# The weighted sum of a 32-wide-head attention, with the values as the loaded operand in four column groups

## The chip, the cores and the metric

The kernel runs on one core of one Trainium2 chip. The metric is the device time of one execution in microseconds (us); the time before is 2815.6 us, the median of three runs (2811.52 to 2818.94). Engines are called as in the profile: PE is TensorE's matmul, PEld its weight load, DVE is VectorE, ACT is ScalarE, POOL is GpSimd, SP is SyncE.

## The reference, cut to what matters

The program is a two-layer network on x of shape (2, 256, 512). Each of six sublayers adds to x: a causal cross attention, a gated delta rule, a mixture of 64 experts, a latent attention over 4096 keys, a self attention and a ternary feed-forward. The change touches the first and the fifth. They have 16 heads of width 32 and 256 queries against 256 keys for each of two batches (the first keeps only 256 of the 4096 context rows, since the mask is causal):

```python
# sublayer 1, q = layernorm(x), kv = ctx @ Wkv_expand.T
scores = jnp.einsum('bhqd,bhkd->bhqk', qh, kh) * inv_sqrt_d
scores = jnp.where(causal, scores, jnp.finfo(scores.dtype).min)
attn = jax.nn.softmax(scores, axis=-1)
out = jnp.einsum('bhqk,bhkd->bhqd', attn, vh)
return out.transpose(0, 2, 1, 3).reshape(b, sq, H) @ Wout.T

# sublayer 5
scores = jnp.einsum('bsnh,btnh->bnst', k, q) / math.sqrt(HEAD_SIZE)
scores = jnp.triu(scores) + -10000.0 * jnp.tril(ones, k=-1)
attn = jax.nn.softmax(scores, axis=2)
out = jnp.einsum('bnkq,bknh->bqnh', attn, v)
return out.reshape(b, s, NUM_HEADS * HEAD_SIZE) @ Wo + bo
```

All arithmetic in these two sublayers is float32.

## The kernel before, in words

The stages of the program run one after the other: the engines meet between stages. Both attentions are one function, `attention_stage`, called with the tag l0x for the cross attention and l1a for the self attention; tiles carry these tags in the profile. Inside it every engine has a program of its own, written out by hand, and semaphores tie them together.

A *unit* is one head of one batch (32 units), a *quad* four units: four heads that fill the 128 partitions of one chunk of 128 features, in one batch (8 quads, counted Q). There are two query tiles and two key tiles of 128. In l0x the block of late keys and early queries is masked and left out, so a unit has 3 blocks of 128x128; in l1a it has all 4.

The stage first projects keys, values and queries (L289, L297, L305), then runs this pipeline:

- `scores(Q)` (L323): eight matmuls for a quad, four heads side by side, each in its own 32 rows of PE. They fill four PSUM banks, so the next quad's scores wait for `s_free`, which DVE gives when it has read all four.
- DVE reads each unit's scores once, writes them to `E` and the row's negated maximum to `nmax` (`maxima`, L466). In l1a it first zeroes the masked triangle in PSUM for the four units (`masked`, L456).
- ACT takes the exponential in place (`exps`, L412, two instructions a unit).
- PE transposes the 3 or 4 blocks of the unit into PSUM (`transposes`, L330), and ACT, or DVE for the second unit of a quad, copies them to `ET` in SBUF (`copies`, L419 and L483). There are three `ET` tiles.
- `weighted(U)` (L346): each 128x128 block of transposed weights is loaded into PE, and 33 columns stream against it: the head's 32 values and a column of ones, whose result is the row's sum.
- `normalise(Q)` on DVE: the reciprocal of the 8 sums of a partition (L473), and one multiply of the quad's result into `O` (L475).

On PE the order is a loop over steps s: scores of a quad every fourth step, the transposes of unit s - 2 (`T_LAG`), the weighted sum of unit s - 3 (`AV_LAG`). ACT's order is: exponentials of unit s, copy of unit s - 2. When all scores are read, PE turns `O` back into features by queries (`turned`, L354, 16 transposes, with four copies by ACT, L423), and multiplies by the output weights (`projected`, L360, 16 matmuls of 512 columns). DVE adds the result to x (L500, in l1a also the bias, L503).

A float32 matmul is two LDWEIGHTS and two MATMUL instructions in the trace, a transpose one of each.

Of the kernel before, what the change touches and what calls it, by code (L numbers as in the profile page):

```python
# [13 lines left out]
P = 128  # L14
# [155 lines left out]
def attention_stage(nc, g, tag, wq, wk, wv, wo, kvT, kv_dram, bias, masked_score, prefetch=None):  # L170


    H, HD = 16, 32
    SCALE = HD ** -0.5
    KC = kvT.shape[1]
    KT = SEQ // P
# [3 lines left out]
    DEEP = 8  # L180
    NET = 3
    T_LAG, AV_LAG = 2, 3
    ON_DVE = 1
    BIG = 3e38
    drop = masked_score < -1e30
    blocks = [(k, t) for k in range(KT) for t in range(KT) if k <= t or not drop]
# [10 lines left out]
    with ExitStack() as ctx:  # L197
# [3 lines left out]
        qT, kT = m.sb("qT", [P, DC, TOK]), m.sb("kT", [P, DC, TOK])  # L201
        v = m.sb("v", [P, NT, H, HD + 1])
        O, OT = m.sb("O", [P, NT, D]), m.sb("OT", [P, DC, TOK])
        keep = m.sb("keep", [P, P])
# [3 lines left out]
        nmax = m.sb("nmax", [P, DEEP, KT])  # L208
        rtotal = m.sb("rtotal", [P, QUAD, KT])
        if bias:  # L210
# [18 lines left out]
        inverted = m.sem("inverted")  # L229
        ot_ready, ot_copied = m.sem("ot_ready"), m.sem("ot_copied")  # L230
        y_ready, y_added = m.sem("y_ready"), m.sem("y_added")
# [29 lines left out]
        @block.gpsimd  # L261
        def _(pool):

            pool.memset(keep[:, :], 1.0).then_inc(masks, 1)
            pool.memset(fill[:, :, :], 0.0).then_inc(masks, 1)
            pool.wait_ge(masks, 2)
            pool.affine_select(out=keep[:, :], in_=keep[:, :], compare_op=ALU.is_ge, fill=0.0, base=0,
                               pattern=[[-1, P]], channel_multiplier=1).then_inc(masks, 1)
            pool.affine_select(out=fill[:, :, :], in_=fill[:, :, :], compare_op=ALU.is_ge,
                               fill=masked_score if drop else masked_score / SCALE, base=0,  # L270
                               pattern=[[P, KT], [-1, SEQ]], channel_multiplier=1).then_inc(masks, 1)
            pool.memset(v[:, :, :, HD:HD + 1], 1.0).then_inc(masks, 1)

        @block.tensor
        def _(pe):
# [51 lines left out]
            def transposes(U):  # L327
                pe.wait_ge(e_ready, U + 1)
                for x, (k, t) in enumerate(blocks):
                    last = nc.tensor.transpose(ETp[U % 2][:, x, :], E[U % DEEP][:, t, k * P:(k + 1) * P], g.ident[:, :])  # L330
                last.then_inc(et_ready, 1)

            def weighted(U):

                Q, j = U // QUAD, U % QUAD
                i, b = Q // BATCH, Q % BATCH
                if j == 0 and Q >= 2:
                    pe.wait_ge(av_out, Q - 1)
                if j == ON_DVE:
                    pe.wait_ge(et_dve, copies_before(U, True))  # L340
                else:
                    pe.wait_ge(et_act, copies_before(U, False))
# [8 lines left out]
            def turned(c):  # L351
                pe.wait_ge(av_out, BATCH * (c + 1))
                for t in range(NT):
                    last = nc.tensor.transpose(OTp[c][:, t * P:(t + 1) * P], O[:, t, c * P:(c + 1) * P], g.ident[:, :])  # L354
                last.then_inc(ot_ready, 1)

            def projected(cs):
                for t in range(NT):
# [24 lines left out]
        @block.scalar  # L383
        def _(act):
# [3 lines left out]
            for n in range(3 * DC):  # L388
# [26 lines left out]
            def copies(U):  # L415
                act.wait_ge(et_ready, U + 1)
                if U >= NET:
                    act.wait_ge(av_ready, U - NET + 1)
                nc.scalar.copy(ET[U % NET][:, :, :], ETp[U % 2]).then_inc(et_act, 1)  # L419

            def keep_turned(c):
                act.wait_ge(ot_ready, c + 1)
                nc.scalar.copy(OT[:, c, :], OTp[c][:, :]).then_inc(ot_copied, 1)  # L423

            for s in range(UNITS + T_LAG):
                if s < UNITS:
                    exps(s)
                if s == UNITS:
                    for c in range(DC - 2):
                        keep_turned(c)  # L430
                if s >= T_LAG and (s - T_LAG) % QUAD != ON_DVE:
                    copies(s - T_LAG)
            for c in range(DC - 2, DC):
                keep_turned(c)

        @block.vector
        def _(dve):
            V = nc.vector
# [31 lines left out]
            def normalise(Q):  # L470
                i, b = Q // BATCH, Q % BATCH
                dve.wait_ge(av_ready, (Q + 1) * QUAD)
                V.reciprocal(rtotal[:, :, :], AV[Q % 2][:, :, :, HD]).then_inc(inverted, 1)  # L473
                dve.wait_ge(inverted, Q + 1)
                V.tensor_tensor(O[:, b * KT:(b + 1) * KT, i * P:(i + 1) * P].rearrange("p t (j n) -> p j t n", j=QUAD),  # L475
                                AV[Q % 2][:, :, :, 0:HD], rtotal[:, :, :].unsqueeze(3).broadcast_to((P, QUAD, KT, HD)),
                                ALU.mult).then_inc(av_out, 1)

            def copies(U):
                dve.wait_ge(et_ready, U + 1)  # L480
                if U >= NET:
                    dve.wait_ge(av_ready, U - NET + 1)
# [2414 lines left out]
```

## The time and the profile before

| | us |
|---|---|
| median of three runs | 2815.6 |
| lowest, highest | 2811.52, 2818.94 |
| the profiled execution's own time | 2818.34 |
| its span, first to last instruction | 2816.6 |
| PE, PEld busy | 2542.5, 1871.3 |
| DVE, ACT, POOL busy | 1756.4, 1221.8, 1114.1 |
| mean clock granted to TensorE | 0.906 of full speed |

The profile page gives busy time per engine, the span in 40 slices of some 70 us, and the costliest groups. The two attention stages are short pieces of the span: l0x lies in the first two slices and l1a near slices 37 to 39. The rows that matter are therefore taken from the trace in narrow windows. Times in them are microseconds from the span's start. A row of the timeline has its start, how long the merged instructions last, engine, line, operation, names, shapes and count; what stands in brackets is how long the engine was idle before it and what released it.

### The profile page before, as it was taken

The page shows a single profiled execution, that of the slowest core. Times are in us where ns is not written, and L with a number is a line of the kernel's source. Part 1 is how long each engine was busy: PE and PEld are TensorE (multiplying, and loading weights), DVE is VectorE, ACT ScalarE, POOL GpSimd, SP SyncE. Part 2 cuts the span into 40 slices and gives each one's busy share as a digit, 9 for nine tenths or more (in the row PEclk, how much of TensorE's full clock was granted, in tenths as well). Part 3 has the DMA queues.
Part 4 walks back from the last instruction along what each step waited for, and adds up shares of the span by engine and source line. Part 5 has one row for each costly group of instructions (what it writes and reads, how often), then busy time and mean ns, then how long its engine had stood idle before and what let it go on. Part 6 is the DMA issues. An engine that isn't in the chain of part 4 may idle for free. (4 is left out here: it accounts for less than half of the span.)

```text
span 2816.6 us, 33759 instructions
## 1 busy us (share of the span) xinstructions
PE 2542.5 (90%) x11900; PEld 1871.3 (66%) x11900; DVE 1756.4 (62%) x3150; ACT 1221.8 (43%) x1632; POOL 1114.1 (40%) x797
## 2 busy tenths in 40 slices
PE   7879999999988599996799999999999999969946
PEld 4757887877773355553477777777777777745924
DVE  2355666666521444442788888888888888732467
ACT  3322222222210122221377777777777777842422
POOL 0010111111100355442377777776676767850002
PEclk8679999999859799998899999999999999978568
DMA  1020000000000899995400000000000000004000
GB/s 57 1 94 16 31 31 31 31 16 31 31 1 0 251 285 298 278 293 146 140 17 27 27 27 27 27 27 27 30 29 27 27 27 23 10 26 168 1 7 16
DMA packets 87685, 186.93 MB, mean 66 GB/s; under 512 B 12963, under 2 KB 32547, under 8 KB 87024
## 3 DMA queue, kind: packets, MB, share of 16 engines
q1 hardware_dynamic: 72864, 158.47, 17.4%
q0 software_dynamic: 14672, 26.50, 4.7%
q8 instruction: 90, 1.47, 0.2%
q14 instruction: 59, 0.48, 0.1%
HBM read 171.82 MB, written 21.50 MB: 69 GB/s over the span
## 5 line engine op out<-in xcount | busy, mean ns | idle before, releaser
L2588 POOL TENSOR_TENSOR lh_acc<-lh_acc,lh_e 128x512 f32<-128x512 f32 x240 | 364.3, 1518 | 281.5 <-ACT lh_e L2475 272.2
L2682 DVE TENSOR_TENSOR lh_lo<-lh_e,lh_hi 128x1024 fp32r<-128x1024 f32 x256 | 445.9, 1742 | 40.4 <-ACT lh_e L2475 40.2
L2591 POOL TENSOR_TENSOR lh_acc<-lh_acc,lh_e 128x512 f32<-128x512 f32 x240 | 375.7, 1566 | 18.8
L2663 DVE TENSOR_REDUCE lh_nmx<-psum 128x1 f32<-128x512 f32 x512 | 334.0, 680 | 75.2 <-PE psum L2285 75.0
L2472 ACT ACTIVATE lh_hi<-psum 128x1024 fp32r<-128x1024 f32 x256 | 262.6, 1026 | 255.9 <-PE psum L2303 255.8
L2466 ACT COPY psum<-lh_mrow 128x1024 f32<-128x1024 f32 x256 | 262.0, 1024 | 5.9
L2475 ACT ACTIVATE lh_e<-psum 128x1024 f32<-128x1024 f32 x256 | 261.1, 1020 | 3.7 <-POOL lh_acc L2591 3.7
L2314 PE MATMUL psum<-lh_hi,la_kv_hl 128*128 128x512 f32 x512 | 243.6, 476 | 0.5 <-ACT lh_cxT L2481 0.5
L2301 PE MATMUL psum<-lh_qh,la_kvT_hi 128*128 128x512 f32 x512 | 202.5, 396 | 0.0
L2315 PE MATMUL psum<-lh_hi,la_kv_hl 128*128 128x512 f32 x512 | 202.5, 395 | 0.0
L2302 PE MATMUL psum<-lh_qh,la_kvT_lo 128*128 128x512 f32 x512 | 200.8, 392 | 0.0
L2303 PE MATMUL psum<-lh_ql,la_kvT_hi 128*128 128x512 f32 x512 | 200.2, 391 | 0.0
L754 PE MATMUL psum<-g_xT,dn_w 128*128 128x512 f32 x384 | 193.7, 633 | 3.2 <-DVE dn_A L1303 2.7
L2285 PE MATMUL psum<-la_kvT_hi,lh_qh 128*128 128x512 f32 x512 | 182.1, 412 | 15.3 <-DVE lh_nmx L2663 14.8
L1689 PE MATMUL psum<-moew_gu,moe_xgT 128*128 128x384 f32 x512 | 179.2, 494 | 3.7 <-DMA moew_wd<-in_L_ffn_w_down 3.7
L690 POOL TENSOR_TENSOR dn_rs<-dn_ss,g_half 128x8 f32<-128x8 f32 x16 | 29.6, 1849 | 360.5 <-DVE dn_ss L1253 360.5
L2318 PE MATMUL psum<-lh_lo,la_kv_hl 128*128 128x512 f32 x512 | 163.5, 400 | 6.4 <-DVE lh_lo L2682 6.2
L151 POOL TENSOR_TENSOR n_rstd<-n_var,g_half 128x4 f32<-128x4 f32 x6 | 6.1, 1021 | 405.4 <-DVE n_var L141 405.4
L1640 POOL DMA_INDIRECT sum<-moe_y,moe_row x64 | 102.3, 1598 | 152.4 <-DMA sum<-moe_y,moe_row 99.7
L1041 ACT COPY dn_X<-psum 128x1024 f32<-128x1024 f32 x40 | 40.5, 1012 | 232.5 <-PE psum L772 232.5
L2285 PEld LDWEIGHTS psum<-la_kvT_hi,lh_qh 128*128 128x128 f32 x512 | 97.3, 191 | 52.5 <-DVE lh_nmx L2663 32.1
L1689 PEld LDWEIGHTS psum<-moew_gu,moe_xgT 128*128 128x128 f32 x512 | 93.9, 194 | 57.4 <-DMA moew_wd<-in_L_ffn_w_down 5.0
(376 smaller groups left out, 5025.3 us busy)
## 6 DMA issues: line engine op xcount, KB each, us to landing
moew_gu<-in_L_ffn_gate_up SPq DMA_DIRECT2D x64, 768.0 KB, 8.3
moew_wd<-in_L_ffn_w_down SPq DMA_DIRECT2D x64, 384.0 KB, 24.2
dn_w<-in_L_attn_W_heads SPq DMA_DIRECT2D x16, 1024.0 KB, 5.6
lh_r<-in_L_xattn_Wq SPq DMA_DIRECT2D x16, 512.0 KB, 3.7
lh_r<-in_L_xattn_Wo SPq DMA_DIRECT2D x16, 512.0 KB, 3.7
lh_r<-in_L_xattn_w_kc_q SPq DMA_DIRECT2D x16, 384.0 KB, 3.1
in_raw_all<-in_ctx SPq DMA_DIRECT2D x16, 256.0 KB, 4.8
ffnw_up<-in_L_ffn_up SPq DMA_DIRECT2D x1, 4096.0 KB, 21.9
```

Source lines behind the costliest of these rows:

```text
L1689: last = mm(GU[a.p][:, 0:2 * F], xgT[a.p][:, c, :], gu[a.o][:, c, :], start=(c == 0), stop=(c == DC - 1))
L2285: mm(dst[:, :], qh[G % 2][:, t * P:(t + 1) * P], kvT_hi[:, k0:k0 + D], start=True, stop=True)\
L2301: mm(SC[n % 2][:, j, :], hi_t, qh[G % 2][:, :], start=False, stop=False, skip_group_check=True)
L2314: mm(AV[:, :], kv_hl[:, tile + j, 0:DL], hi[n % 2][:, j, :], start=(s == 0 and j == 0), stop=False)
L2315: mm(AV[:, :], kv_hl[:, tile + j, DL:2 * DL], hi[n % 2][:, j, :], start=False, stop=False)
L2466: nc.scalar.copy(SC[n % 2], mrow[:, :].unsqueeze(1).broadcast_to((P, 2, D))).then_inc(S["seeded"], 1)
L2472: X(hi[n % 2][:, :, :], SC[n % 2], ACT.Exp).then_inc(S["hi_ready"], 1)
L2475: X(e[n % 2][:, :, :], SC[n % 2], ACT.Exp).then_inc(S["e_ready"], 1)
L2588: nc.gpsimd.tensor_tensor(a, a, e[n % 2][:, 0, :], ALU.add).then_inc(S["summing"], 1)
L2591: nc.gpsimd.tensor_tensor(a, a, e[n % 2][:, 1, :], ALU.add).then_inc(S["summed"], 1)
L2663: V.tensor_reduce(nmx[:, t, c:c + 1], src[:, :], AX.X, ALU.max, negate=True).then_inc(S["max_done"], 1)
L2682: V.tensor_tensor(lo[n % 2][:, :, :], e[n % 2][:, :, :], hi[n % 2][:, :, :].bitcast(F32), ALU.subtract).then_inc(S["lo_ready"], 1)
```

## The change

The weighted sum is turned round and moved from units to quads.

- The value slice of a head (128 keys x 32 features) is the loaded operand, at the head's own 32 columns of PE, and 128 or 256 columns of transposed weights stream against it. The four heads of a quad write partitions 0 to 31, 32 to 63, 64 to 95 and 96 to 127 of one PSUM bank, so that the result is already features by queries.
- The sums come from a second set of the same matmuls with a slice of ones as the loaded operand; each sum then stands on all 32 partitions of its head. `normalise` takes the reciprocal of 128x256 values and writes `OT` at once. `O`, the ones column in `v`, `turned` and its copies go.
- `weighted(Q)` comes once for a quad, at step 4Q + 7 (`OUT_LAG`), with 8 `ET` tiles instead of 3. `normalise` is one quad later. In l1a all transposed blocks are copied by ACT; in l0x DVE still copies one in four.
- `transposes(U)` now waits itself for the copy of unit U - 2, which empties its PSUM bank; before, the weighted sum of that unit stood for this wait.
- At the end the output projection of the first two query tiles stands ahead of the last weighted sum.

```diff
-    NET = 3
-    T_LAG, AV_LAG = 2, 3
-    ON_DVE = 1
+    NET = 2 * QUAD
+    T_LAG, OUT_LAG = 2, 7
+    ON_DVE = 1 if drop else None
...
-        AV = [bank[6 + i][:, 0:QUAD * KT * (HD + 1)].rearrange("p (j t n) -> p j t n", j=QUAD, t=KT)
-              for i in range(2)]
-        OTp = [bank[0], bank[1], bank[2], bank[4]]
+        AV = [bank[6 + i][:, 0:SEQ] for i in range(2)]
+        TOTAL = [bank[6 + i][:, SEQ:2 * SEQ] for i in range(2)]
...
             def transposes(U):
                 pe.wait_ge(e_ready, U + 1)
+                if U >= 2 and (U - 2) % QUAD == ON_DVE:
+                    pe.wait_ge(et_dve, copies_before(U - 2, True))
+                elif U >= 2:
+                    pe.wait_ge(et_act, copies_before(U - 2, False))
...
-            def weighted(U):
+            def weighted(Q):
...
-                for t in range(KT):
-                    ks = [(x, k) for x, (k, q) in enumerate(blocks) if q == t]
-                    for x, k in ks:
-                        last = nc.tensor.matmul(AV[Q % 2][:, j, t, :], ET[U % NET][:, x, :],
-                                                v[:, b * KT + k, i * QUAD + j, :],
-                                                start=(k == ks[0][1]), stop=(k == ks[-1][1]))
+                for out, ones in ((AV[Q % 2], False), (TOTAL[Q % 2], True)):
+                    for k in range(KT):
+                        xs = [x for x, (kk, t) in enumerate(blocks) if kk == k]
+                        q0 = blocks[xs[0]][1] * P
+                        for j in range(QUAD):
+                            r = slice(j * HD, (j + 1) * HD)
+                            lhs = g.ones[:, r] if ones else v[:, b * KT + k, i * P + j * HD:i * P + (j + 1) * HD]
+                            last = nc.tensor.matmul(out[r, q0:q0 + len(xs) * P], lhs,
+                                                    ET[(Q * QUAD + j) % NET][:, xs[0]:xs[-1] + 1, :],
+                                                    start=(k == 0), stop=(k == KT - 1))
                 last.then_inc(av_ready, 1)
...
-            for s in range(UNITS + AV_LAG):
+            for s in range(UNITS + T_LAG):
                 if s < UNITS and s % QUAD == 0:
                     scores(s // QUAD)
-                if s == UNITS:
-                    pe.wait_ge(s_free, UNITS)
-                    for c in range(DC - 1):
-                        turned(c)
-                if 0 <= s - T_LAG < UNITS:
+                if s >= T_LAG:
                     transposes(s - T_LAG)
-                if s >= AV_LAG:
-                    weighted(s - AV_LAG)
-            pe.wait_ge(ot_copied, DC - 1)
+                if s >= OUT_LAG and (s - OUT_LAG) % QUAD == 0:
+                    weighted((s - OUT_LAG) // QUAD)
             pe.wait_ge(loads["wo"], 16)
-            projected(range(DC - 1))
-            turned(DC - 1)
-            pe.wait_ge(ot_copied, DC)
-            projected(range(DC - 1, DC))
+            pe.wait_ge(s_free, UNITS)
+            pe.wait_ge(av_out, BATCH * (DC - 1))
+            projected(range(NT // 2), range(DC - 1))
+            weighted(QUADS - 1)
+            projected(range(NT // 2, NT), range(DC - 1))
+            pe.wait_ge(av_out, QUADS)
+            projected(range(NT), range(DC - 1, DC))
...
-                V.reciprocal(rtotal[:, :, :], AV[Q % 2][:, :, :, HD]).then_inc(inverted, 1)
+                V.reciprocal(rtotal[:, :], TOTAL[Q % 2]).then_inc(inverted, 1)
                 dve.wait_ge(inverted, Q + 1)
-                V.tensor_tensor(O[:, b * KT:(b + 1) * KT, i * P:(i + 1) * P].rearrange("p t (j n) -> p j t n", j=QUAD),
-                                AV[Q % 2][:, :, :, 0:HD], rtotal[:, :, :].unsqueeze(3).broadcast_to((P, QUAD, KT, HD)),
-                                ALU.mult).then_inc(av_out, 1)
+                V.tensor_tensor(OT[:, i, b * SEQ:(b + 1) * SEQ], AV[Q % 2], rtotal[:, :], ALU.mult).then_inc(av_out, 1)
...
-                if Q:
-                    normalise(Q - 1)
-                copies(Q * QUAD + ON_DVE)
+                if Q >= 2:
+                    normalise(Q - 2)
+                if ON_DVE is not None:
+                    copies(Q * QUAD + ON_DVE)
+            normalise(QUADS - 2)
             normalise(QUADS - 1)
```

On PE, in the steady part of l0x, a quad stands in the program before as follows (scores of a quad, then transposes and weighted sum of one unit after the other; the last two columns of a row are the shape streamed and the count):

```order
L323 MATMUL psum<-l0x_kT,l0x_qT 128x128 x4
L323 MATMUL psum<-l0x_kT,l0x_qT 128x256 x4
L330 MATMUL psum<-g_ident,l0x_E 128x128 x3
L346 MATMUL psum<-l0x_v,l0x_ET 128x33 x3
L330 MATMUL psum<-g_ident,l0x_E 128x128 x3
L346 MATMUL psum<-l0x_v,l0x_ET 128x33 x3
L330 MATMUL psum<-g_ident,l0x_E 128x128 x3
L346 MATMUL psum<-l0x_v,l0x_ET 128x33 x3
```

In the changed program the same place on PE reads so; scores are L319, the weighted sum is L349, and the shape there is that of the result:

```order
L319 MATMUL psum<-l0x_kT,l0x_qT 128x128 x4
L319 MATMUL psum<-l0x_kT,l0x_qT 128x256 x4
L330 MATMUL psum<-g_ident,l0x_E 128x128 x12
L349 MATMUL psum<-l0x_ET,l0x_v 32x256 x4
L349 MATMUL psum<-l0x_ET,l0x_v 32x128 x4
L349 MATMUL psum<-l0x_ET,g_ones 32x256 x4
L349 MATMUL psum<-l0x_ET,g_ones 32x128 x4
L319 MATMUL psum<-l0x_kT,l0x_qT 128x128 x4
```

Twelve matmuls of 33 columns in four places have become sixteen of 128 or 256 columns in one, and that one place is directly ahead of the next quad's scores.

At the end of l0x on PE the changed program has this; the last scores are those of the row ahead of it:

```order
L330 MATMUL psum<-g_ident,l0x_E 128x128 x6
L357 MATMUL psum<-l0x_wo,l0x_OT 128x512 x6
L349 MATMUL psum<-l0x_ET,l0x_v 32x256 x4
L349 MATMUL psum<-l0x_ET,l0x_v 32x128 x4
L349 MATMUL psum<-l0x_ET,g_ones 32x256 x4
L349 MATMUL psum<-l0x_ET,g_ones 32x128 x4
L357 MATMUL psum<-l0x_wo,l0x_OT 128x512 x10
```

The transposes of `O` (L354 before) are gone, and 6 of the 16 matmuls of the output projection stand ahead of the last weighted sum.

## Rows read from the trace of the kernel before

**Rows 1.** The page's second part: granted TensorE clock in 40 slices, in tenths.

```profile
PEclk8679999999859799998899999999999999978568
```

**Rows 2.** Stretches: length, busy us (instructions) of PE, PEld, DVE, ACT, POOL; clock; DMA.

```profile
47.30:50.70 3.40, 1.86 (x12) 1.37 (x12) 2.17 (x13) 3.25 (x9) 0.00 (x0) 1.00 0.02 5
68.70:77.68 8.98, 8.98 (x53) 8.27 (x52) 3.50 (x19) 4.22 (x11) 0.00 (x0) 0.50 0.00 0
113.30:115.59 2.29, 2.29 (x12) 2.29 (x13) 0.00 (x0) 0.68 (x2) 0.00 (x0) 0.50 0.00 0
115.59:118.53 2.94, 2.94 (x28) 2.85 (x26) 0.00 (x0) 1.94 (x4) 0.00 (x0) 1.00 0.00 0
2660.50:2672.20 11.70, 11.56 (x64) 10.51 (x64) 5.49 (x23) 4.86 (x11) 0.00 (x0) 0.50 0.00 0
```

**Rows 3.** Timeline, PE in l0x.

```profile
30.90 13.90 PE L305 MATMUL psum<-g_xT,l0x_wq 128*128 128x512 f32 x32
45.47 0.94 PE L323 MATMUL psum<-l0x_kT,l0x_qT 32*128 32x128 f32 x16 [0.68 <-ACT l0x_qT L405]
49.94 0.86 PE L346 MATMUL psum<-l0x_v,l0x_ET 128*128 128x33 f32 x6 [0.51 <-ACT l0x_ET L419]
50.72 1.67 PE L323 MATMUL psum<-l0x_kT,l0x_qT 32*128 32x128 f32 x16
...
104.64 1.66 PE L323 MATMUL psum<-l0x_kT,l0x_qT 32*128 32x128 f32 x16
...
130.22 3.70 PE L360 MATMUL psum<-l0x_wo,l0x_OT 128*128 128x512 f32 x8 [0.67 <-ACT l0x_OT L423]
```

**Rows 4.** Timeline, weight loads (PEld) in l0x.

```profile
71.91 0.69 PEld L330 LDWEIGHTS psum<-g_ident,l0x_E 128*128 128x128 f32 x3
72.59 1.40 PEld L346 LDWEIGHTS psum<-l0x_v,l0x_ET 128*128 128x128 f32 x6
...
116.66 0.40 PEld L330 LDWEIGHTS psum<-g_ident,l0x_E 128*128 128x128 f32 x3
```

**Rows 5.** Timeline, ACT in l0x.

```profile
47.34 2.18 ACT L412 ACTIVATE l0x_E<-l0x_E,l0x_nmax 128x128 f32<-128x128 f32 x6 [1.92 <-DVE l0x_nmax L466]
...
107.05 0.80 ACT L412 ACTIVATE l0x_E<-l0x_E,l0x_nmax 128x128 f32<-128x128 f32 x2 [4.06 <-DVE l0x_nmax L466]
...
108.12 0.80 ACT L412 ACTIVATE l0x_E<-l0x_E,l0x_nmax 128x128 f32<-128x128 f32 x2
```

**Rows 6.** Timeline, PE in l1a.

```profile
2580.12 0.94 PE L323 MATMUL psum<-l1a_kT,l1a_qT 32*128 32x128 f32 x16 [1.63 <-DVE psum L452]
...
2586.33 1.92 PE L346 MATMUL psum<-l1a_v,l1a_ET 128*128 128x33 f32 x8
...
2588.18 1.66 PE L323 MATMUL psum<-l1a_kT,l1a_qT 32*128 32x128 f32 x16
...
2660.50 1.66 PE L323 MATMUL psum<-l1a_kT,l1a_qT 32*128 32x128 f32 x16
...
2690.43 3.70 PE L360 MATMUL psum<-l1a_wo,l1a_OT 128*128 128x512 f32 x8 [0.68 <-ACT l1a_OT L423]
```

**Rows 7.** Timeline, ACT in l1a.

```profile
2583.31 2.50 ACT L412 ACTIVATE l1a_E<-l1a_E,l1a_nmax 128x256 f32<-128x256 f32 x6 [4.10 <-DVE l1a_nmax L466]
...
2664.37 0.91 ACT L412 ACTIVATE l1a_E<-l1a_E,l1a_nmax 128x256 f32<-128x256 f32 x2 [6.37 <-DVE l1a_nmax L466]
...
2665.65 0.91 ACT L412 ACTIVATE l1a_E<-l1a_E,l1a_nmax 128x256 f32<-128x256 f32 x2
```

**Rows 8.** Timeline, DVE: the last add of l0x and of l1a.

```profile
133.96 0.69 DVE L500 TENSOR_TENSOR g_x<-g_x,psum 128x512 f32<-128x512 f32 x1 [0.17 <-PE psum L360]
...
2696.29 0.69 DVE L503 TENSOR_TENSOR g_x<-g_x,l1a_bo 128x512 f32<-128x512 f32 x1
```

**Rows 9.** Groups by line: reciprocals on DVE; busy us, mean ns, idle before.

```profile
L473 DVE RECIPROCAL l0x_rtotal<-psum 128x8 f32<-128x8 f32 x8 | 1.7, 208 | 28.3 <-PE psum L346 28.3
...
L2689 DVE RECIPROCAL lh_rt<-psum 128x4 f32<-128x4 f32 x16 | 2.7, 170 | 6.6 <-PE psum L2325 6.6
```

More of the change, by code:

```diff
@@ L174, in attention_stage @@
     SCALE = HD ** -0.5
+    drop = masked_score < -1e30
     KC = kvT.shape[1]
@@ L201, in attention_stage @@
         qT, kT = m.sb("qT", [P, DC, TOK]), m.sb("kT", [P, DC, TOK])
-        v = m.sb("v", [P, NT, H, HD + 1])
-        O, OT = m.sb("O", [P, NT, D]), m.sb("OT", [P, DC, TOK])
+        v, OT = m.sb("v", [P, NT, D]), m.sb("OT", [P, DC, TOK])
         keep = m.sb("keep", [P, P])
@@ L208, in attention_stage @@
         nmax = m.sb("nmax", [P, DEEP, KT])
-        rtotal = m.sb("rtotal", [P, QUAD, KT])
+        rtotal = m.sb("rtotal", [P, SEQ])
         if bias:
@@ L229, in attention_stage @@
         inverted = m.sem("inverted")
-        ot_ready, ot_copied = m.sem("ot_ready"), m.sem("ot_copied")
         y_ready, y_added = m.sem("y_ready"), m.sem("y_added")
@@ L271, in _ @@
                                pattern=[[P, KT], [-1, SEQ]], channel_multiplier=1).then_inc(masks, 1)
-            pool.memset(v[:, :, :, HD:HD + 1], 1.0).then_inc(masks, 1)
         @block.tensor
@@ L331, in transposes @@
                 last.then_inc(et_ready, 1)
-            def weighted(U):
-                Q, j = U // QUAD, U % QUAD
+            def weighted(Q):
                 i, b = Q // BATCH, Q % BATCH
-                if j == 0 and Q >= 2:
+                last_unit = Q * QUAD + QUAD - 1
+                if Q >= 2:
                     pe.wait_ge(av_out, Q - 1)
[L339 to L342, printed above, removed]
-                for t in range(KT):
-                    ks = [(x, k) for x, (k, q) in enumerate(blocks) if q == t]
-                    for x, k in ks:
-                        last = nc.tensor.matmul(AV[Q % 2][:, j, t, :], ET[U % NET][:, x, :],
-                                                v[:, b * KT + k, i * QUAD + j, :],
-                                                start=(k == ks[0][1]), stop=(k == ks[-1][1]))
-                last.then_inc(av_ready, 1)
@@ L351, in turned @@
[L351 to L358, printed above, removed]
+                pe.wait_ge(et_act, copies_before(last_unit, False))
+                if ON_DVE is not None:
+                    pe.wait_ge(et_dve, copies_before(last_unit, True))
@@ L359, in projected @@
+                last.then_inc(av_ready, 1)
+            def projected(ts, cs):
+                for t in ts:
                     for c in cs:
@@ L395, in _ @@
                         continue
-                    nc.scalar.copy(v[:, o, :, 0:HD], bank[n % 4][:, :].rearrange("p (h d) -> p h d", d=HD)
-                                   ).then_inc(proj_out, 1)
+                    nc.scalar.copy(v[:, o, :], bank[n % 4][:, :]).then_inc(proj_out, 1)
                 else:
@@ L417, in copies @@
                 if U >= NET:
-                    act.wait_ge(av_ready, U - NET + 1)
+                    act.wait_ge(av_ready, (U - NET) // QUAD + 1)
                 nc.scalar.copy(ET[U % NET][:, :, :], ETp[U % 2]).then_inc(et_act, 1)
-            def keep_turned(c):
-                act.wait_ge(ot_ready, c + 1)
-                nc.scalar.copy(OT[:, c, :], OTp[c][:, :]).then_inc(ot_copied, 1)
             for s in range(UNITS + T_LAG):
@@ L427, in _ @@
                     exps(s)
-                if s == UNITS:
-                    for c in range(DC - 2):
-                        keep_turned(c)
                 if s >= T_LAG and (s - T_LAG) % QUAD != ON_DVE:
                     copies(s - T_LAG)
-            for c in range(DC - 2, DC):
-                keep_turned(c)
         @block.vector
@@ L444, in _ @@
                     dve.wait_ge(proj_out, n)
-                    V.tensor_tensor(v[:, t, :, 0:HD], bank[n % 4][:, :].rearrange("p (h d) -> p h d", d=HD),
-                                    bv[:, :].rearrange("p (h d) -> p h d", d=HD), ALU.add).then_inc(proj_out, 1)
-            dve.wait_ge(masks, 5)
+                    V.tensor_tensor(v[:, t, :], bank[n % 4][:, :], bv[:, :], ALU.add).then_inc(proj_out, 1)
+            dve.wait_ge(masks, 4)
             if not drop:
@@ L471, in normalise @@
                 i, b = Q // BATCH, Q % BATCH
-                dve.wait_ge(av_ready, (Q + 1) * QUAD)
-                V.reciprocal(rtotal[:, :, :], AV[Q % 2][:, :, :, HD]).then_inc(inverted, 1)
+                dve.wait_ge(av_ready, Q + 1)
+                if Q:
+                    dve.wait_ge(av_out, Q)
+                V.reciprocal(rtotal[:, :], TOTAL[Q % 2]).then_inc(inverted, 1)
                 dve.wait_ge(inverted, Q + 1)
-                V.tensor_tensor(O[:, b * KT:(b + 1) * KT, i * P:(i + 1) * P].rearrange("p t (j n) -> p j t n", j=QUAD),
-                                AV[Q % 2][:, :, :, 0:HD], rtotal[:, :, :].unsqueeze(3).broadcast_to((P, QUAD, KT, HD)),
-                                ALU.mult).then_inc(av_out, 1)
+                V.tensor_tensor(OT[:, i, b * SEQ:(b + 1) * SEQ], AV[Q % 2], rtotal[:, :], ALU.mult).then_inc(av_out, 1)
             def copies(U):
@@ L481, in copies @@
                 if U >= NET:
-                    dve.wait_ge(av_ready, U - NET + 1)
+                    dve.wait_ge(av_ready, (U - NET) // QUAD + 1)
                 V.tensor_copy(ET[U % NET][:, :, :], ETp[U % 2]).then_inc(et_dve, 1)
@@ L493, in _ @@
                 dve.sem_inc(s_free, QUAD)
-                if Q:
-                    normalise(Q - 1)
-                copies(Q * QUAD + ON_DVE)
+                if Q >= 2:
+                    normalise(Q - 2)
+                if ON_DVE is not None:
+                    copies(Q * QUAD + ON_DVE)
+            normalise(QUADS - 2)
             normalise(QUADS - 1)
```

1 line of the change is left out of this document (removed).

## The prediction

> **What bounds the kernel now.** I read the page first. Its clock line [rows 1] is low in the second slice and near the end, where the two attention stages lie. Then I read busy time by stretch [rows 2]: through a quad of l0x (68.70 to 77.68 us) PE is busy for 8.98 of 8.98 us at clock 0.50, that is 1.2 GHz, while DVE is busy for 3.50 and ACT for 4.22. A quad of l1a looks the same: 11.56 of 11.70 us, DVE 5.49, ACT 4.86. So PE bounds both stages. Third, the timeline shows what fills PE: a unit's weighted sum is six weight loads in 1.40 us, twice its transposes' 0.69 [rows 4]. It is bound by loading 128 columns to stream 33.
>
> The yardstick is from scores to scores. In l0x the scores of quads 0, 1 and 7 start at 45.47, 50.72 and 104.64 [rows 3]: 5.25 us, then six quads of 8.99. In l1a, 2580.12, 2588.18 and 2660.50 [rows 6]: 8.06, then six of 12.05. From the last scores to the end of the last add [rows 8] it is 134.65 - 104.64 = 30.0 and 2696.98 - 2660.50 = 36.5 us.
>
> **The new weighted sum.** 32 MATMULs of 512 columns take 13.90 us at full clock [rows 3], 0.43 each, so 256 columns cost 0.215 and 128 columns 0.107, and at clock 0.50 twice that. A quad of l0x has 16 instructions of 256 columns and 16 of 128: 5.12 us one after the other. l1a has 32 of 256: 6.83. Whether the four column groups run side by side no row shows. The nearest are the scores, which use four row groups. Their 8 instructions of 128 and 8 of 256 columns would take 2.56 us in a line and took 0.94 at full clock [rows 3]: a quarter, 0.64, and 0.30 of latency. The bounds are a quarter and the whole. I take the quarter plus 0.30: l0x 1.58 us at full clock and 2.86 at 0.50, l1a 2.01 and 3.71, against four times 1.40 now in l0x.
>
> The Trainium skill ("TensorE: Matmul & The Clock Gate", Part 3, what overlaps and what doesn't) says that a weight load overlaps matmuls in flight only when the row group differs; here all four heads use all rows, which speaks against side by side. By that rule alone the serial rival below holds. The same page's table of measured packings has three column tiles at 2.38x, which speaks the other way; no run so far shows either for this shape.
>
> **The next bound.** With PE faster, a ring of waits is late next. Scores of the next quad stand behind the transposes of this quad's second unit and a weighted sum; those transposes wait for ACT, and ACT's next exponentials for the scores. One turn is:
> - ACT: exponentials, copy, exponentials, copy. From one unit's exponentials to the next is 108.12 - 107.05 = 1.07 [rows 5], so 2.14 in l0x; 1.28 [rows 7], so 2.56 in l1a. 0.10 to PE.
> - The unit's transposes: 0.40 at full clock, 0.69 at 0.50 [rows 4]; four thirds of it in l1a, 0.53 and 0.92.
> - The weighted sum, as above.
> - From scores to first exponentials: 47.34 - 45.47 = 1.87 at full clock, 107.05 - 104.64 = 2.41 at 0.50 [rows 3, 5]. In l1a, with DVE's masking, 3.19 and 3.87 [rows 6, 7].
>
> Sums: l0x 6.1 at full clock and 8.2 at 0.50; l1a 8.4 and 11.2. PE's own work at 0.50 is less than the ring: the quad now, less 4 x 1.40, plus 2.86, is 6.3 in l0x. ACT in l1a gets the fourth copy, about 0.6 beside its 4.86 [rows 2]: 5.5, hidden. What follows a weighted sum on PE is the scores, so the ring pays it whole; the new wait in the transposes is in the ring's ACT term.
>
> **The clock.** It is what I know least. It was 1.00 in a stretch where PE was busy for 1.86 of 3.40 us, and fell to 0.50 behind it (47.30 us in [rows 2]). It rose at 115.59 behind 2.29 us of back-to-back transposes [rows 2]. The new ring at 0.50 has over 5 us of dense work (transposes, weighted sum, scores, transposes), so I expect it to rise; at full clock PE then rests for 2 to 3 us a quad behind ACT, so I expect it to fall again. I take a mixture: two thirds at full clock in l0x, 6.8 us a quad, and half in l1a, 9.75. All full and all low are the bounds.
>
> The Trainium skill ("TensorE: Matmul & The Clock Gate", Part 4, PE-mode transpose) says that transposes do not count as activity that frees the clock. By it the stages would stay low more easily. The stretch ahead of 115.59, only transposes of `O` and then full clock, disagrees, so the trace decides; the low case stands below with its own chance.
>
> **The sum, in the profiled execution's 2818.3 us.**
> 1. Six quads: l0x 6 x (8.99 - 6.8) = 13.1; l1a 6 x (12.05 - 9.75) = 13.8.
> 2. Head: the first scores-to-scores loses a unit's weighted sum: 50.72 - 49.94 plus the 0.51 wait ahead of it = 1.3 [rows 3], and 2588.18 - 2586.33 = 1.9 [rows 6]. 3.2.
> 3. Tail. After the last scores at full clock in l0x: 1.87 + 2.14 + 0.10 + 0.40 to the second unit's transposes, weighted sum 1.58, two units' transposes 0.8, 0.2 of wait: 7.1. Then 12 projections (5.15), weighted sum 1.58, 12 projections (5.15), and from the last group of eight to the last add 134.65 - 130.22 = 4.43 [rows 3, 8]: 23.4, against 30.0. At 0.50 up to the projections, 26.1. Between them 24.8: 5.2 gained. The same in l1a with 2696.98 - 2690.43 = 6.55 [rows 6, 8]: 28.6 and 32.0 against 36.5: 6.2 gained.
>
> Together 41.5: 2776.8. The profiled run lies 2.7 above the median, so 2774 for the median.
>
> Edits at nothing: the values' copy without the ones column, and POOL's memset, lie under the projections. The reciprocal of 256 values has no row. 4 values take 170 ns and 8 take 208 [rows 9]; the slope of 9.5 ns a value makes 2.6 us, and a rate like the other DVE work about 0.3. I take the low end, nearest in kind to the other passes over PSUM. Even 2.6 makes DVE 3.50 + 2.4 = 5.9 in l0x, inside 6.1, and 5.49 + 2.4 - 0.7 (the copy that left) = 7.2 in l1a, inside 8.4. In the tail six projections (2.6) and more cover it. It is behind the maxima on DVE and nobody in the ring waits for it. The cover is thin in l0x: a full-clock ring with a slow reciprocal has 0.2 us to spare.
>
> **Rivals.**
> - *All at full clock.* For: the dense stretch. Against: the rests. Six rings of 6.1 and 8.4 save 17.3 + 21.9, tail 6.6 + 7.9, head 3.2: 57, so 2759 by the median.
> - *All low.* For: both stages lay at 0.50 throughout with PE busy. Six rings of 8.2 and 11.2 save 4.7 + 5.1, tail 3.9 + 4.5, head 3.2: 21, so 2794.
> - *Column groups in a line, slower than before.* For: no row shows them together, and all stream through the same rows. Place: the weighted sum in the ring. Price at full clock: 5.12 + 0.3 for 1.58, 3.84 a quad in l0x, and 5.12 in l1a. The rings are then 9.9 and 13.5, above the 8.99 and 12.05 of now. Loss 6 x 0.95 + 6 x 1.45 = 14.4, tails +1.1 and +2.3 (two weighted sums each), head -3.2: 14.6 slower, 2830. It decides from a weighted sum of about 4.5 us in l0x and 5.7 in l1a, i.e. where the groups gain less than 1.2 times. Low clock throughout would make it about 2920.
> - *Two at a time.* The weighted sum is twice the quarter: +1.28 and +1.71 for each of 8 quads, 24 us on 2774: 2798.
>
> **How the numbers follow.** Mixture 0.45 (2766 to 2784, own range), all full 0.17, all low 0.13, two at a time 0.08, in a line 0.15, something else 0.02. Within 0.3% (8 us) of 2815.6, about what a measurement can tell from no change, lie only partly overlapped groups: 0.05, taken half from the last two. That gives faster 0.81, same 0.05, slower 0.14. The range is 2753 (all full, less some 5 for the spread of runs) to 2808, which leaves out the serial case.
>
> **What would show it.** L349: 32 instructions within 1.6 to 2.9 us in l0x, four starting together; apart, the main step is wrong. Scores-to-scores of 6 to 8 us in l0x and 8.4 to 11 in l1a. ACT's exponentials waiting for DVE's `nmax` behind the scores as the longest wait. The clock between 0.6 and 1.0 in both stages; 0.50 throughout is the low rival. DVE's new reciprocal near 0.3 us; above 2.6 it enters the ring. The stages between should stay as long as they were, within a few us.

## The result and the profile after

| | before | changed |
|---|---|---|
| median, us | 2814.19 (4 runs) | 2766.17 (4 runs, 2763.73 to 2779.99) |
| ratio | | 0.9838, 95% interval 0.9802 to 0.9873 |
| profiled execution, us | 2818.34 | 2763.73 |
| its span, us | 2816.6 | 2762.0 |
| l0x, first scores to last add | 89.2 | 68.9 |
| from there to l1a's first scores | 2445.5 | 2434.5 |
| l1a, first scores to last add | 116.9 | 95.1 |

The changed kernel is 1.6% faster; 2774 was forecast. In the ratios one execution of 6982.28 us (among the four of the run with the loops exchanged) is left out. In the two profiled executions the attention stages give 20.3 and 21.8 us, 42 together. The forecast sum had 41.5. Another 11 us of the 54.6 between the spans lie in stages that the change doesn't touch; a section below says what they are.

The clock line of the page after, in 40 slices, is the counterpart of [rows 1]. The first three slices read 9, 7, 9 where they read 8, 6, 7, and the last five 8, 8, 8, 6, 8 where they read 7, 8, 5, 6, 8:

```profile
PEclk9799999999869799997899999999999999988868
```

The stretches of the changed kernel's six quads, from the scores of quad 1 to those of quad 7, first l0x, then l1a (length, busy us and instructions of PE, PEld, DVE, ACT, POOL, then clock):

```profile
48.65:90.65 42.00, 31.29 (x362) 19.19 (x361) 28.20 (x113) 25.21 (x70) 0.00 (x0) 0.84 0.00 1
2554.17:2613.49 59.32, 40.52 (x385) 23.56 (x384) 35.92 (x130) 32.69 (x76) 0.00 (x0) 0.79 0.01 1
```

Against [rows 2], PE is no longer busy all the time: 31.3 of 42.0 us. A quad takes 42.00 / 6 = 7.0 us in l0x (8.99 before) and 59.32 / 6 = 9.9 in l1a (12.05 before). The clock is between its two levels, 0.84 and 0.79 where it was 0.50.

The timeline of the changed kernel in l0x shows one turn of the ring at full clock, scores at 62.12, and the next one, on whose way the clock falls (scores at 69.34). Rows of PE:

```profile
60.23 0.52 PE L330 MATMUL psum<-g_ident,l0x_E 128*128 128x128 f32 x3 [0.55 <-ACT l0x_ET L413]
60.68 0.86 PE L349 MATMUL psum<-l0x_ET,l0x_v 128*32 128x256 f32 x16
61.35 0.83 PE L349 MATMUL psum<-l0x_ET,g_ones 128*32 128x256 f32 x16
62.12 0.94 PE L319 MATMUL psum<-l0x_kT,l0x_qT 32*128 32x128 f32 x16
...
65.11 0.52 PE L330 MATMUL psum<-g_ident,l0x_E 128*128 128x128 f32 x3 [1.25 <-ACT l0x_ET L413]
66.17 0.52 PE L330 MATMUL psum<-g_ident,l0x_E 128*128 128x128 f32 x3 [0.54 <-ACT l0x_ET L413]
66.62 1.51 PE L349 MATMUL psum<-l0x_ET,l0x_v 128*32 128x256 f32 x16
67.90 1.51 PE L349 MATMUL psum<-l0x_ET,g_ones 128*32 128x256 f32 x16
69.34 1.02 PE L319 MATMUL psum<-l0x_kT,l0x_qT 32*128 32x128 f32 x12
```

A weighted sum with 32 matmul instructions takes 62.12 - 60.68 = 1.44 us at full clock and 69.34 - 66.62 = 2.72 where the clock falls. The columns streamed in a line would take 5.12 at full clock: the four column groups run side by side. Ahead of it PE rests twice, for 1.25 and 0.54 us, each time until ACT has copied a unit.

The same stretch on ACT and DVE: the exponentials that the scores at 62.12 release, the next unit's, and the new reciprocal.

```profile
63.80 0.80 ACT L406 ACTIVATE l0x_E<-l0x_E,l0x_nmax 128x128 f32<-128x128 f32 x2 [1.94 <-DVE l0x_nmax L449]
64.87 0.80 ACT L406 ACTIVATE l0x_E<-l0x_E,l0x_nmax 128x128 f32<-128x128 f32 x2
...
65.65 1.76 DVE L458 RECIPROCAL l0x_rtotal<-psum 128x256 f32<-128x256 f32 x1 [0.21 <-DVE l0x_nmax L449]
```

In l1a a turn at full clock has these two rows of PE, the weighted sum and the scores behind it:

```profile
2591.83 1.07 PE L349 MATMUL psum<-l1a_ET,l1a_v 128*32 128x256 f32 x16
...
2593.69 0.94 PE L319 MATMUL psum<-l1a_kT,l1a_qT 32*128 32x128 f32 x16
```

In l0x, from scores to exponentials it is 63.80 - 62.12 = 1.68 us, and a unit's exponentials with the copy ahead of the next take 1.07, as before. From the first exponentials to the second unit's transposes it is 66.17 - 63.80 = 2.37, the transposes take 66.62 - 66.17 = 0.45, and the weighted sum 1.44 at full clock. The four add up to 5.94 us, one turn at full clock. The waits in the stretch of six quads of l0x, longest first in total (who waited for whom, total us, times, longest), read:

```profile
ACT l0x_E L406 <- DVE l0x_nmax L449: 15.0, 6, 3.6
PEld psum L330 <- ACT l0x_E L406: 13.2, 12, 1.5
PE psum L330 <- ACT l0x_ET L413: 10.7, 12, 1.3
DVE l0x_E L449 <- PE psum L319: 9.8, 6, 3.2
```

Every engine waits for another: ACT for DVE, PE for ACT, DVE for PE. That is the *ring*: a chain of waits that closes on itself, from one quad's scores to the next. No engine is full.

The end of l0x on PE, and the last add on DVE:

```profile
97.36 5.32 PE L357 MATMUL psum<-l0x_wo,l0x_OT 128*128 128x512 f32 x12
102.60 0.86 PE L349 MATMUL psum<-l0x_ET,l0x_v 128*32 128x256 f32 x16
103.28 0.83 PE L349 MATMUL psum<-l0x_ET,g_ones 128*32 128x256 f32 x16
104.04 8.85 PE L357 MATMUL psum<-l0x_wo,l0x_OT 128*128 128x512 f32 x20
...
112.93 0.69 DVE L485 TENSOR_TENSOR g_x<-g_x,psum 128x512 f32<-128x512 f32 x1 [0.17 <-PE psum L357]
```

The projection runs on with only the last weighted sum in between. From the last scores (90.65) to the end of the last add (113.62) it is 23.0 us, against 30.0.

### The profile page after: what moved, and what is told of

Read it like the earlier page. It is cut to its first block and busy times, and to the rows that moved or that the text cites. A ratio compares the mean times of both kernels' runs of the same rounds, so it can differ in the third digit from the quotient of the medians.

```text
span 2762.0 us, 33873 instructions
## 1 busy us (share of the span) xinstructions
PE 2459.6 (89%) x11932; PEld 1770.6 (64%) x11932; DVE 1776.4 (64%) x3142; ACT 1217.8 (44%) x1632; POOL 1115.3 (40%) x795
## 5 line engine op out<-in xcount | busy, mean ns | idle before, releaser
L2576 POOL TENSOR_TENSOR lh_acc<-lh_acc,lh_e 128x512 f32<-128x512 f32 x240 | 375.9, 1566 | 18.8
L1786 DVE SCALAR_TENSOR_TENSOR moe_th<-moe_th,psum 128x192 f32<-128x192 f32 x64 | 22.7, 354 | 166.8 <-ACT moe_th L1702 166.8
```

The costliest lines, as they stand in the source:

```text
L2576: nc.gpsimd.tensor_tensor(a, a, e[n % 2][:, 1, :], ALU.add).then_inc(S["summed"], 1)
```

## The experiments

The theory is the ring: one turn is ACT's two units, a unit's transposes, the weighted sum, and the way from scores to exponentials, and a quad takes as long as the turn at the clock then granted. The main rival is that the amount of PE's work bounds, wherever it stands. A quad's time below is the mean from the scores of quad 1 to those of quad 7; stage times run from the first scores to the end of the last add.

| run | median, us | quad l0x, l1a | stage l0x, l1a | stretch between |
|---|---|---|---|---|
| before | 2814 to 2816 | 8.99, 12.05 | 89.2, 116.9 | 2445.5 |
| changed | 2766.2 | 7.0, 9.9 | 68.9, 95.1 | 2434.5 |
| changed again | 2770.2 | 6.7, 9.8 | 69.0, 94.8 | 2447.5 |
| weighted sum behind the scores | 2740.5 | 5.0, 6.8 | 58.2, 77.6 | 2434.2 |
| PE's rest filled with matmuls | 2753.2 | 5.94, 8.5 | 62.5, 85.1 | 2438.6 |
| PE's rest filled with transposes | 2755.2 | 5.94, 8.5 | 62.5, 85.1 | 2444.7 |
| no matmuls with ones | 2758.7 | 5.7, 9.3 | 60.5, 89.7 | 2445.5 |
| loops exchanged | 2771.3 | 6.9, 9.9 | 70.0, 95.3 | 2440.8 |
| one column group | 2836.6 | 9.1, 13.9 | 89.1, 129.5 | 2444.9 |
| order alone, on the kernel before | 2843.0 | 10.1, 14.1 | 98.0, 132.5 | 2446.7 |
| reciprocal taken twice | 2781.0 | 6.9, 9.9 | 70.6, 95.2 | 2452.6 |
| one copy in four on DVE in l1a | 2774.1 | 6.8, 9.8 | 69.8, 94.7 | 2448.3 |

**The weighted sum out of the ring.**

```diff
-    T_LAG, OUT_LAG = 2, 7
+    T_LAG, OUT_LAG = 2, 8
```

> The changed kernel with OUT_LAG 8: the weighted sum of a quad stands behind the next scores and one unit's transposes instead of directly ahead of the scores. Ring theory: the weighted sum leaves the ring, which in l0x becomes 2.14 + 0.1 + 0.4 + 1.87 = 4.5 us at full clock (5.4 at 0.50), so ACT's own 4.6 to 5.0 takes over: about 5.0 us a quad against 7.0; in l1a 6.4 at full clock and 7.5 at 0.50 against 9.9. About 12 + 18 = 30 us below the changed kernel, 2736. Rival (PE's work bounds, wherever it stands): the same work in another order, no change from 2766 within 8 us, quads of 7.0 and 9.9.

Measured 2740.46 us, ratio to before 0.9743 (0.9714 to 0.9771). The ring theory holds and the rival falls: the same instructions in another order save 26 us more. The 26 us hold two things, a shorter ring and a higher clock. The next experiment has the ring of the changed kernel at nearly full clock, with stages of 62.5 and 85.1 us; this one has 58.2 and 77.6. Of the 28 us that the stages give against the changed kernel, by that comparison some 12 come from the shorter turn and some 16 from the clock. Two steady stretches of this kernel, five quads of l0x and three of l1a:

```profile
53.31:78.19 24.88, 21.30 (x301) 13.38 (x301) 23.30 (x94) 19.98 (x56) 0.00 (x0) 1.00 0.01 2
2564.07:2583.58 19.51, 15.49 (x193) 9.46 (x192) 18.77 (x67) 15.65 (x37) 0.00 (x0) 1.00 0.01 2
```

The clock is 1.00 in both, and DVE is now busy for 23.30 of 24.88 and 18.77 of 19.51 us. The next bound is DVE, not ACT as I had expected in l0x; by the sum, the reciprocal's 1.76 us, for which the forecast had 0.3, makes the difference; no run took it out. In l1a the ring was expected at 6.4 us a quad, close to the 6.5 measured, so there the two bounds lie near each other. One quad on DVE in l1a, with the next reciprocal 6.50 us behind this one, begins:

```profile
2562.96 1.76 DVE L458 RECIPROCAL l1a_rtotal<-psum 128x256 f32<-128x256 f32 x1 [0.21 <-DVE l1a_nmax L449]
...
2564.75 0.42 DVE L460 TENSOR_TENSOR l1a_OT<-psum,l1a_rtotal 128x256 f32<-128x256 f32 x1
...
2565.09 1.42 DVE L439 TENSOR_TENSOR psum<-psum,l1a_keep 128x256 f32<-128x256 f32 x4
```

and behind them eight reads of the scores. This version beats both kernels.

**The clock.**

```diff
             def transposes(U):
+                if U % QUAD == 0 and U >= QUAD:
+                    q = U // QUAD - 1
+                    if q >= 2:
+                        pe.wait_ge(av_out, q - 1)
+                    for _ in range(2 if drop else 5):
+                        nc.tensor.matmul(AV[q % 2], g.ident[:, :], qT[:, 0, 0:SEQ], start=True, stop=True)
                 pe.wait_ge(e_ready, U + 1)
```

> The changed kernel with matmuls whose result nobody reads, in the rest of PE ahead of a quad's first transposes: 2 of 256 columns in l0x (0.86 us at full clock), 5 in l1a (2.15 us). If the fall of the clock in the rests is what keeps the quads at 7.0 and 9.9 us, the clock stays at 1.00 through most of both stages and quads take 6.1 to 6.3 and 8.4 to 8.7: 6 x 0.8 + 6 x 1.3 = 13 us below the changed kernel, 2753. If the work of PE bounds, 8 x 0.9 + 8 x 2.2 = 24 us above it, 2790.

Measured 2753.16 us (ratio 0.9777, 0.9761 to 0.9793). More work on PE made the kernel 13 us faster. Stretches of this kernel in l0x and l1a:

```profile
48.00:84.00 36.00, 30.38 (x378) 20.20 (x382) 27.87 (x117) 25.80 (x73) 0.00 (x0) 1.00 0.01 2
2552.00:2603.00 51.00, 44.63 (x446) 31.21 (x444) 35.92 (x130) 32.75 (x76) 0.00 (x0) 0.96 0.01 2
```

The clock stayed at 1.00 through l0x, and every quad took 5.94 us there and 8.36 in l1a once the clock was up. These are the ring's full-clock values by themselves; the forecast had 6.1 and 8.4. Busy time by itself does not tell the clock: in the kernel before PE was busy for 8.98 of 8.98 us and the clock was 0.50 [rows 2]. What kept it low there no run isolated.

In the next run the filler is transposes:

```diff
-                    for _ in range(2 if drop else 5):
-                        nc.tensor.matmul(AV[q % 2], g.ident[:, :], qT[:, 0, 0:SEQ], start=True, stop=True)
+                    for _ in range(8 if drop else 20):
+                        nc.tensor.transpose(AV[q % 2][:, 0:P], g.ident[:, :], g.ident[:, :])
```

> As filler, but PE's rest is filled with transposes of the identity, 8 in l0x and 20 in l1a (about as long as filler's matmuls at full clock). If transposes hold the clock up as matmuls do, quads take 5.9 and 8.4 us as with filler, 2753. If they do not count, the clock falls as in the changed kernel or more often, quads of 7 and 10 us, 2766 to 2775.

Measured 2755.20 us. The row in l0x:

```profile
50.00:85.00 35.00, 29.54 (x394) 20.94 (x396) 27.18 (x111) 24.80 (x69) 0.00 (x0) 1.00 0.01 2
```

The clock stays at 1.00 again and the quads are 5.94 and 8.37. Transposes held the clock up as matmuls did. The Trainium skill ("TensorE: Matmul & The Clock Gate", Part 4, PE-mode transpose) says that they do not count as activity in the same way; the clock of 1.00 with them, against 0.84 without, contradicts that for float32 transposes in this kernel.

**What a microsecond of the weighted sum costs.**

```diff
-                for out, ones in ((AV[Q % 2], False), (TOTAL[Q % 2], True)):
+                for out, ones in ((AV[Q % 2], False),):
...
-                V.reciprocal(rtotal[:, :], TOTAL[Q % 2]).then_inc(inverted, 1)
+                V.reciprocal(rtotal[:, :], AV[Q % 2]).then_inc(inverted, 1)
```

> The changed kernel without the matmuls with ones: the sums are left out and the reciprocal is taken of the weighted sum itself. The weighted sum halves: 0.64 us less a quad at full clock in l0x and 1.28 at 0.50, 0.85 and 1.7 in l1a. Ring theory: each microsecond of it is paid whole, 6 x 0.8 + 6 x 1.2 and two halves in each tail (about 3.5): 15 us below the changed kernel, 2751; less by up to 4 if the clock falls more often. Rival (it lies hidden behind ACT): below 4 us.

Measured 2758.73 us, 7 below the changed kernel where 15 was expected. The two stages gave 8.4 and 5.4 us, 14 together; the rest of the difference is in the stretch between them (2445.5 in this trace). In l0x, where some 6.5 had been expected, full-clock quads are 5.3 instead of 5.94: the 0.64 us of the half weighted sum are paid whole, as the ring says. In l1a, where some 9 us had been expected, the clock took a part back: 0.69 over the six quads, where the changed kernel has 0.79:

```profile
2556.41:2612.11 55.70, 38.86 (x289) 22.80 (x289) 35.91 (x130) 32.67 (x76) 0.00 (x0) 0.69 0.00 1
```

With less work in the ring PE ran at the low clock for longer. It did not rest for a larger share of the time: it was idle for 16.8 of 55.7 us here and for 18.8 of 59.3 in the changed kernel. In l0x the clock was 0.85, as high as with both halves. Why l1a lost clock is not shown.

**The column groups.** First, whether the overlap depends on the order of the heads:

```diff
-                    for k in range(KT):
...
-                        for j in range(QUAD):
+                    for j in range(QUAD):
+                        for k in range(KT):
```

> The changed kernel with the loops over key tiles and heads exchanged, so that the four instructions (six or eight with both sets) of a head follow one another on the same column group before the next head's. If column groups run side by side only where neighbouring instructions go to different groups, most of the overlap goes: the weighted sum takes 2 to 4 times as long, quads get 2 to 4 us longer, 2790 to 2830, which prices the rival of groups in a line. If PE holds a queue for each group that is deep enough, no change: 2766.

Measured 2771.28 us (ratio 0.9834, 0.9815 to 0.9854). The stages are 1.1 and 0.2 us longer, no change beyond the spread, and the weighted sum lasts 1.48 us, from 76.12 to the scores at 77.60, instead of 1.44. Matmuls of other column groups start although four instructions of one group stand ahead of them in the program.

Then the rival with groups in a line, by force. From the third quad on all heads write column group 0:

```diff
+                            o = r if Q < 2 else slice(0, HD)
-                            last = nc.tensor.matmul(out[r, q0:q0 + len(xs) * P], lhs,
+                            last = nc.tensor.matmul(out[o, q0:q0 + len(xs) * P], lhs,
...
-                                                    start=(k == 0), stop=(k == KT - 1))
+                                                    start=(k == 0 and (Q < 2 or j == 0)),
+                                                    stop=(k == KT - 1 and (Q < 2 or j == QUAD - 1)))
```

> The changed kernel with all four heads of a quad on column group 0 (from the third quad on), so that their matmuls can't run side by side; the columns streamed are the same, the result of those quads is left wrong. It prices the rival of groups in a line. Four rings a stage have it: 5.9 + 3.8 = 9.8 us a quad in l0x and 8.4 + 5.1 = 13.5 in l1a at full clock (now 7.0 and 9.9 in the mixture), and two weighted sums in each tail: 4 x 2.8 + 4 x 3.6 + 2 x 3.8 + 2 x 5.1 = 43 above the changed kernel, 2809. If groups never overlapped much in the changed kernel, less than 10 above it.

Measured 2836.59 us (ratio 1.0072, 1.0046 to 1.0097): 0.7% slower than before. Rows of this kernel, PE in l0x:

```profile
87.61 2.79 PE L350 MATMUL psum<-l0x_ET,l0x_v 128*32 128x256 f32 x16
90.24 2.76 PE L350 MATMUL psum<-l0x_ET,g_ones 128*32 128x256 f32 x16
92.93 0.94 PE L319 MATMUL psum<-l0x_kT,l0x_qT 32*128 32x128 f32 x16
```

The weighted sum is 92.93 - 87.61 = 5.32 us for 1.44, and the full-clock quad 9.82, as worked out for this rival (9.9). In l1a the clock was 0.84 and the quads took 15.1 to 16.5 where 13.5 was expected at full clock; that, and 10 us more in the stretch between the stages, make 70 us above the changed kernel instead of 43. The weight loads of this weighted sum, 16 of its 32, by line (busy us, mean ns of one, idle before):

```profile
L350 PEld LDWEIGHTS psum<-l0x_ET,g_ones 128*32 128x32 f32 x16 | 1.8, 110 | 0.8
```

The 32 loads of 0.11 us make 3.5 us, and yet the 5.32 us are little more than the 5.12 that the columns stream for.

**The order alone.** The kernel before with the new place of the weighted sums, which keep their form:

```diff
-    NET = 3
-    T_LAG, AV_LAG = 2, 3
+    NET = 8
+    T_LAG, AV_LAG = 2, 7
...
-                if s >= AV_LAG:
-                    weighted(s - AV_LAG)
+                if s >= AV_LAG and (s - AV_LAG) % QUAD == 0:
+                    for u in range(QUAD):
+                        weighted(s - AV_LAG + u)
```

> The kernel before with the new order alone: 8 ET tiles, transposes that wait for the copy, and the weighted sums of a quad (still 128 columns loaded for 33 streamed) together at step 4Q + 7. Ring theory at clock 0.50: l0x 2.14 + 0.1 + 0.69 + 4 x 1.28 (PE pace) + 0.3 + 2.41 = 10.8 against 8.99, l1a 2.56 + 0.1 + 0.92 + 4 x 1.7 + 0.3 + 3.87 = 14.6 against 12.05: 6 x 1.8 + 6 x 2.5 = 26 us slower than before, 2842. Rival (PE's work bounds, in whatever order): 2816, same as before.

Measured 2842.97 us (ratio 1.0081, 1.0056 to 1.0106), 27 slower than before where 26 was expected. Rows of this kernel on PE:

```profile
84.12 0.87 PE L334 MATMUL psum<-g_ident,l0x_E 128*128 128x128 f32 x3 [0.19 <-ACT l0x_ET L424]
84.79 5.17 PE L350 MATMUL psum<-l0x_v,l0x_ET 128*128 128x33 f32 x24
89.89 1.67 PE L323 MATMUL psum<-l0x_kT,l0x_qT 32*128 32x128 f32 x16
```

Quads are 10.55 us where the clock is low. So the change has two parts of opposite sign: the swapped operands, and an order that by itself costs. The swap, with the shorter tail that it allows, is worth 2843 - 2766 = 77 us in this order. The order costs 27 us with the old form, against a weighted sum behind each unit. With the new form, the place directly ahead of the scores costs 26 us against the place one step later, the clock's part included.

**Two things that I had put off the ring.**

```diff
+                V.reciprocal(rspare[:, :], TOTAL[Q % 2]).then_inc(inverted, 1)
                 V.reciprocal(rtotal[:, :], TOTAL[Q % 2]).then_inc(inverted, 1)
-                dve.wait_ge(inverted, Q + 1)
+                dve.wait_ge(inverted, 2 * Q + 2)
```

> The changed kernel with the reciprocal of 128x256 sums (1.76 us each in the trace) taken twice. Predicted to be off the ring: in quads at 7.0 and 9.9 us DVE's 4.7 and 6.0 us of work become 6.5 and 7.8, which fits, so under 5 us in all (only full-clock quads of 6.1 in l0x lose some 0.4). If DVE were the next bound, 6 x 1.76 x 2 = 21 us more, 2787.

Measured 2780.95 us, 15 above the changed kernel where under 5 was expected. The quads did not move, 6.9 and 9.9 us, and the stages took 70.6 and 95.2, less than 2 us more in all. The rest stands in the stretch between the stages, 2452.6 us in this trace against 2434.5. By the stage times the reciprocal is off the ring; by the medians alone that could not have been told.

```diff
-    ON_DVE = 1 if drop else None
+    ON_DVE = 1
```

> The changed kernel with one copy in four back on DVE in l1a as before (the copy of a quad's second unit). The ring holds the copies of units 4Q-2 and 4Q-1 only, which stay on ACT: no change, 2766 within 4. If ACT's work counted, 8 x 0.47 = 4 us less.

Measured 2774.06 us (2763.8 to 2778.68), and stages of 69.8 and 94.7: no effect in l1a (95.1 before this edit). Again the median moved by more than the stages, 8 us where within 4 was expected.

**The stretch between.** The changed kernel once more:

> The changed kernel once more, unaltered. The two attention stages should take 69 and 95 us again, within 2. The stretch between them, which the change does not touch, took 2435 us in the first trace of it and 2446 in that of before; if that difference came with the change it is 2435 again, if it is a spread of the stretch itself it lies anywhere from 2435 to 2453, as in the traces of the experiments so far.

Measured 2770.17 us (ratio 0.9830, 0.9804 to 0.9856). The last add of l0x and the first scores of l1a in this trace:

```profile
112.64 0.69 DVE L485 TENSOR_TENSOR g_x<-g_x,psum 128x512 f32<-128x512 f32 x1 [0.17 <-PE psum L357]
...
2560.84 0.94 PE L319 MATMUL psum<-l1a_kT,l1a_qT 32*128 32x128 f32 x16 [1.63 <-DVE psum L435]
```

and in the first trace of the changed kernel, against the add that ends at 113.62:

```profile
2548.12 0.94 PE L319 MATMUL psum<-l1a_kT,l1a_qT 32*128 32x128 f32 x16 [1.63 <-DVE psum L435]
```

The same program took 2434.5 us between the stages in one execution and 2447.5 in another. The 11 us that this stretch seems to give beside the change lie within its own spread. Over all traces here it lies between 2434 and 2453. Why it spreads was not settled; the granted clock changes level at other places of it from trace to trace, but no run isolated that.

## Why the prediction was right

The forecast was 2774, in 2753 to 2808; the median is 2766.2, and 2770.2 in the second set. By its steps:

1. *PE bounds, by loading 128 columns to stream 33.* Held: with the operands swapped PE is busy for 31.3 of 42.0 us.
2. *Four column groups side by side, a quarter plus 0.30.* 1.58 and 2.01 us were forecast at full clock; it is 1.44 in l0x and 2593.69 - 2591.83 = 1.86 in l1a (from its first matmul to the scores). This is one quad's reading at full clock in each stage. The price of the rival in a line, 9.9 a quad, was measured as 9.82.
3. *The ring is next.* Held, and it is the step that made the number right. Its full-clock sums of 6.1 and 8.4 were measured as 5.94 and 8.36. In l0x the way from scores to exponentials is 1.68 us where 1.87 stood, the weighted sum 1.44 for 1.58, and the rest of the turn 2.82 for 2.64. PE's own work alone (6.3 a quad in l0x at 0.50, less above it) would have promised more than came. The wait that I named as the longest, ACT for `nmax`, is the longest.
4. *A mixture of clocks.* 6.8 and 9.75 a quad were forecast, 7.0 and 9.9 measured (6.7 and 9.8 in the second trace), at 0.84 and 0.79 of full clock. Two thirds and one half of the time at full clock were a choice between two bounds; the rows give 0.68 and 0.58 (0.84 = 0.68 + 0.32 / 2). That the choice came so close is luck, since no row gave the share. That the clock is a part of the ring is shown by both fillers.
5. *Head.* 3.89 and 6.05 us to the second quad's scores against 5.25 - 1.3 and 8.06 - 1.9: held.
6. *Tail.* 24.8 and 30.3 us were forecast. 23.0 and 2643.22 - 2613.49 = 29.7 were measured: 2.4 us more gain. In l0x that is luck of the clock: it was 1.00 from the last scores to the last add in this trace, while in the second trace the same piece took 25.1 us at 0.91:

```profile
90.65:113.62 22.97, 20.45 (x134) 10.09 (x130) 11.97 (x27) 4.86 (x13) 0.00 (x0) 1.00 0.00 1
88.27:113.33 25.06, 22.52 (x134) 11.20 (x130) 12.07 (x27) 4.86 (x13) 0.00 (x0) 0.91 0.00 0
```

7. *The reciprocal at 0.3 us.* This step missed. I took the low bound for a price that the trace did not have:

```profile
L458 DVE RECIPROCAL l0x_rtotal<-psum 128x256 f32<-128x256 f32 x8 | 14.1, 1756 | 6.4 <-PE psum L349 5.2 <-DVE l0x_nmax L449 1.1
```

It is 1756 ns, 6.9 ns a value, much nearer to the slope of [rows 9] (9.5 ns a value, 2.6 us) than to a pass of the usual kind. It did no harm in the changed kernel, because the cover that the prediction named was there. It does in the version with the weighted sum behind the scores, where DVE is the bound.

The stages gave 42.1 us against 41.5 in the sum, which is closer than the terms deserve: the quads gave 11.9 and 13.0 instead of 13.1 and 13.8, and the tails made up for it. The stages between were to stay within a few us; they were 11 shorter in the first trace, which lies within their own spread. The median came out 8 us lower than forecast in the first set and 4 in the second, within what the untouched stretch varies by.

One of the prediction's side sums is low: groups in a line at the low clock throughout come, by its own terms, to some 2937 us (rings of 15.9 and 21.4), not 2920. Nothing else hangs on it.

## What to carry to other kernels

When an operation gets faster on a full engine, add up the ring of waits that will hold next, at both clocks, before taking the saved work as gain: here a quad of l0x had 6.3 us of PE work left even at the low clock, the clock rose as well, and it still took 7.0. Work that stands directly ahead of the instruction that feeds the other engines is paid whole; one step later it was off the ring, and with the clock that rose beside it the program gained another 26 us. And judge an edit of a few us by the stages it touches, since the rest of a long program moved by up to 18 us between executions, and by 13 between two of the same program.

## What the runs showed of the hardware

Float32 matmuls with 32 loaded columns ran on four column groups side by side at nearly four times the rate in a line (5.32 us against 1.44), with all 128 rows in use, and the order of the heads in the program did not matter. Weight loads overlapped matmuls: with all heads on one group the weighted sum took 5.32 us for 5.12 of columns, so nearly all of the 3.5 us of loads were hidden. The Trainium skill ("TensorE: Matmul & The Clock Gate", Part 3, what overlaps and what doesn't) says that loads overlap only when the row group differs; all heads use all rows here, and these rows disagree. In the changed kernel, useless matmuls or transposes in its rests raised the clock from 0.84 to 1.00 in l0x and took 13 and 11 us off the program.
